# Score steps over two banks, a norm scale by feature, and a per-operation schedule in a two-layer attention kernel

## The edit

- A score step (`mx`, `ex`) now holds both halves and writes two banks, with the four products alternating between the halves. All score steps share three pairs of banks. VectorE's maximum and ScalarE's exp read 1024 elements per partition at once. There are three probability buffers in place of two.
- The two value products of a pair of groups go to one bank, which is one of two that all dense products use as well. One transpose, one reciprocal, one multiplication and one transpose back follow where there were two of the first three.
- Norms 0, 2, 3 and 4 leave out scale and shift by token; ScalarE applies them by feature (two activations, scale and bias per partition) when it evacuates the transposed tensor, in full float32, and VectorE makes the high and the low part with two copies and a subtraction. The residual of the first block is scaled apart on GpSimd.
- FF2 is four steps of 8 matmuls that add up in one bank, in place of one step of 32.
- The split products order their twelve matmuls over both halves of a bank (high part of the moving operand first).
- The warm matmuls write to the bank that the step behind them uses, after the wait for that bank; there is no bank of their own. Their number comes from the new schedule.
- `merge` is replaced by `order_ops`: every operation of every engine is an item of its own, with needs, units that it takes and gives (bank pairs, banks, buffers), costs, a tail and a table of bonuses.
- GpSimd fills one key stack at the start, some buffers are shared otherwise, and semaphore waits that are already known to be past are left out.

```diff
-PSUM_MAX, PSUM_EXP = 2, 2
+BANK_PAIRS, BANK_ONES = 3, 2
+PROBS_BUFS = 3
...
-        dense_ps = ps("dense_ps", [P, 2, 2, S])
-        max_ps = ps("max_ps", [P, PSUM_MAX, 2, S])
-        exp_ps = ps("exp_ps", [P, PSUM_EXP, 2, S])
-        pv_ps = ps("pv_ps", [P, 1, 2 * S])
-        warm_ps = ps("warm_ps", [P, 4, P])
+        pair_ps = ps("pair_ps", [P, BANK_PAIRS, 2, 2, S])
+        one_ps = ps("one_ps", [P, BANK_ONES, 2, S])
...
                     elif is_score(step):
-                        bank_ = score_bank(step)
...
+                        if l == 1:
+                            for h in range(HALVES):
+                                nc.tensor.matmul(pair[:, h], ident_bf[:], bias.to_broadcast([P, 2, S]), start=True, stop=False)
                         for k in range(2):
-                            mm = score_product(step, bank_, k)
-                        mm.then_inc((max_full if kind == "max" else exp_full).sem, 1)
+                            for h in range(HALVES):
+                                r = slice(HROWS * h, HROWS * h + HROWS)
+                                mm = nc.tensor.matmul(pair[:, h, k], left[r, s, slot + k, P * t:P * t + P],
+                                                      right[r, s, slot + k], start=(l != 1), stop=(l != 1 or k == 1))
+                        mm.then_inc(full.sem, 1)
...
+                    if is_score(step):
+                        pair = pair_ps[:, UNIT["pair", step]]
+                        before = PREVIOUS["pair", step]
+                        if before:
+                            if not past("pe", taken(before).sem, taken(before).after(before)):
+                                pe.wait_ge(taken(before).sem, taken(before).after(before))
+                        warm(pair[:, 0], WARMERS[step])
...
                         for t in range(TT):
-                            for k in range(NF):
+                            for k in range(2 * c, 2 * c + 2):
                                 mm = nc.tensor.matmul(d[:, t], hid[:, k, P * t:P * t + P], ff2_w[:, l, k],
-                                                      start=(k == 0), stop=(k == NF - 1))
+                                                      start=(k == t == 0), stop=(k == NF - 1), skip_group_check=True)
...
+                    elif kind == "mx":
...
+                        nc.vector.tensor_reduce(found, pair_ps[:, UNIT["pair", step]], AX.X, ALU.max
+                                                ).then_inc(taken(step).sem, 1)
...
+                    elif kind == "pt":
...
+                        nc.vector.transpose(pv_t[:, s], one_ps[:, UNIT["one", step]].rearrange("p g q -> p (g q)")
+                                            ).then_inc(evac(step).sem, 2)
...
                     elif kind == "th":
-                        act.wait_ge(dense_full.sem, dense_full.after(step))
-                        nc.scalar.activation(hT[:, s, 0], d, ACT.Copy).then_inc(ev, 1)
...
+                        for f in range(FT):
+                            g, b = (FT * (l + n * len(SIDES)) + f for n in range(2))
+                            nc.scalar.activation(h_full[:, s, f], d[:, f], ACT.Identity, bias=side_col[:, b:b + 1],
+                                                 scale=side_col[:, g:g + 1]).then_inc(ev, 1)
...
+                    elif kind == "hl":
...
+                            last = nc.vector.tensor_copy(hT[:, s, 0, f], h_full[:, s, f])
...
+                        nc.vector.tensor_tensor(hT[:, s, 1], h_full[:, s], hT[:, s, 0].bitcast(F32), ALU.subtract
+                                                ).then_inc(h_lo.sem, 1)
...
+                                last = nc.vector.tensor_scalar(hx[:, s, t], y[:, s, t], mv[:, s, t, 0:1],
+                                                               rstd[:, s, t:t + 1], ALU.subtract, ALU.mult)
```

More of the change, by code:

```diff
@@ L66 @@
 SPLIT_OF = {n: f"qkv{n[1]}" for n in QKV}
-PSUM_MAX, PSUM_EXP = 2, 2
+BANK_PAIRS, BANK_ONES = 3, 2
+PROBS_BUFS = 3
+SIDES = (0, 2, 3, 4)
 WARM_US, WARM_SHARE, WARM_MOST, WARM_FIRST = 0.22, 0.55, 40, 7
[L74 to L91, removed]
@@ L117, in cost @@
[L117 to L126, removed]
@@ L129, in needed @@
[L129 to L183, removed]
@@ L311, in maxima @@
-def maxima(l, s, meanwhile=()):
-    first, second = ([("max", l, s, hs, t, sp, h) for sp in range(2) for t in range(TT) for h in range(HALVES)]
-                     for hs in range(2))
-    return (first + [("ng", l, s, 0)] + second[:NM_AT] + [("nm", l, s, 0)] + list(meanwhile) + second[NM_AT:]
-            + [("ng", l, s, 1), ("nm", l, s, 1)])
-def exps(s):
-    return [("exp", l, s, g, kt, h) for l in range(3) for g in range(GROUPS) for kt in range(TT) for h in range(HALVES)]
-def products(l, s):
-    return [step for f in range(FT) for step in (("pv", l, s, 2 * f), ("pv", l, s, 2 * f + 1), ("oc", l, s, f))]
@@ L348, in attentions @@
-def attentions(s):
-    return (products(0, s) + [("rows", 1, s)] + products(1, s)
-            + [("rows", 2, s), ("k", 2, s), ("stk", 2, s), ("v", 2, s)] + products(2, s))
-def side(s):
-    return [("v0", 0, s), ("rx", 0, s)]
-WEIGHTS = [("split", n, 0, i) for n in SPLITS for i in range(PIECES[n[:3]])]
-LOADS = [("load", n, 0) for n in AFTER]
-FIXED = [("mk", 0, 0), ("fill", 0, 1), ("m1", 0, 0), ("fold", 0, 0)]
-STEPS, PLACED = merge([lane(0), exps(0), attentions(0), lane(1), exps(1), attentions(1), side(0), side(1),
-                       LOADS, WEIGHTS, FIXED])
@@ new lines, with order_ops, tail_of, stage @@
+DMA_OF = {(kind, l, s, r): "sync" for kind in ("stq", "stk") for l in range(3) for s in range(LANES) for r in range(3)}
+DMA_OF.update({("stk", 0, s, r): "scalar" for s in range(LANES) for r in range(3)})
+COUNTS = {"pair": BANK_PAIRS, "one": BANK_ONES, "probs": PROBS_BUFS, "qT": 1, "kT": 1, **{f"hid{c}": 1 for c in range(NF // 2)}}
+def order_ops(ops, bonus, jitter=None):
+    after = {}
+    for x, (_, needs, _, _, _) in ops.items():
+        for y in needs:
+            after.setdefault(y[:2], []).append((x, y[2] if len(y) > 2 else 0.0))
+    tail = {}
+    def tail_of(x):
+        stack = [x]
+        while stack:
+            y = stack[-1]
+            if y in tail:
+                stack.pop()
+                continue
+            left = [z for z, _ in after.get(y, ()) if z not in tail]
+            if left:
+                stack.extend(left)
+                continue
+            us, _, _, _, lands = ops[y]
+            tail[y] = us + TAIL_US[y[0]] + lands + HOP + max([tail[z] - early for z, early in after.get(y, ())], default=0.0)
+            stack.pop()
+        return tail[x]
+    def stage(step):
+        kind, l = step[0], step[1]
+        if kind in ("ff1", "ff2") or kind in ("th", "hl") and l in (0, 3) or kind in ("ls", "lr", "lz", "ln", "rs"):
+            return 3 + ((l > 2) if kind not in ("ff1", "ff2") else l)
+        return l
+    rank, number = {}, {x: n for n, x in enumerate(ops)}
+    for x in ops:
+        engine, step = x
+        lane = step[2]
+        rank[x] = (tail_of(x) + bonus.get(("lane", lane), 0) + bonus.get((stage(step), lane), 0) * (step[0] not in ("load", "split"))
+                   + bonus.get(step[0], 0) + bonus.get((engine, step[0]), 0) + (jitter or {}).get(x, 0.0))
+    waiting = {x: len(v[1]) for x, v in ops.items()}
+    ready = {}
+    done, free = {}, dict(FREE_AT)
+    units = {k: [0.0] * n for k, n in COUNTS.items()}
+    order = {e: [] for e in FREE_AT}
+    unit_of = {}
+    pool = {e: set() for e in FREE_AT}
+    for x, n in waiting.items():
+        if not n:
+            pool[x[0]].add(x)
+            ready[x] = LANDS.get(x, 0.0)
+    left = len(ops)
+    mode = None
+    while left:
+        best = None
+        for e, xs in pool.items():
+            if not xs:
+                continue
+            heads = []
+            for x in xs:
+                at = max(free[e], ready[x])
+                for n, take in enumerate(ops[x][2]):
+                    at = max(at, min(units[take[0]]) - (ops[x][0] if n else 0.0))
+                if at < float("inf"):
+                    heads.append((at, x))
+            if not heads:
+                continue
+            first = min(at for at, _ in heads)
+            if best is None or first < best[0]:
+                best = (first, e, heads)
+        if best is None:
+            return None
+        first, e, heads = best
+        window = bonus.get(("window", e), 0.3)
+        at, x = max((h for h in heads if h[0] <= first + window), key=lambda h: (rank[h[1]] - h[0], -number[h[1]]))
+        us, needs, takes, gives, lands = ops[x]
+        for take in takes:
+            times = units[take[0]]
+            n = min(range(len(times)), key=lambda n: times[n])
+            times[n] = float("inf")
+            unit_of[take] = n
+        if e == "tensor":
+            now = 64 if x[1][0] in ("mx", "ex") else 32 if x[1][0] == "pv" else 128
+            if mode != now:
+                us = us + 0.1
+            mode = now
```

(144 more changed lines are left out.)

917 lines of the change are left out of this document (500 added, 417 removed), and 3 rows, old and new, of the table COST.

## The program it belongs to

```python
# x, ctx: (16, 256, 256); 16 heads of 16; FF = 1024
# block 0: x = layernorm(attention(q=x, k=ctx, v=ctx) @ w_out + b_out + x)      (16x16 weights per head, key mask)
#          x = layernorm(relu(x @ w_ff1 + b1) @ w_ff2 + b2 + x)
# block 1: h = layernorm(x, ln1);  x = x + mha(h, h, h, tgt_mask) @ wo + bo     (256x256 weights, mask 256x256)
#          h = layernorm(x, ln2);  x = x + mha(h, ctx, ctx) @ wo + bo           (no mask)
#          h = layernorm(x, ln3);  x = x + relu(h @ ff_w1 + b1) @ ff_w2 + b2
def mha(...):
    scores = jnp.einsum('bqhd,bkhd->bhqk', Q, K) / np.sqrt(HEAD_DIM)
    scores = jnp.where(mask, scores, -jnp.inf)
    attn = jax.nn.softmax(scores, axis=-1)
    return jnp.einsum('bhqk,bkhd->bqhd', attn, V).reshape(Bq, Tq, C) @ wo + bo
```

## Baseline

| what | us |
|---|---|
| measured time, median of 3 (295.13 to 305.39) | 303.36 |
| span of the profiled execution, its slowest core | 293.0 |
| spans of all cores | 277.3 to 293.0 |
| TensorE busy, of it warm matmuls | 269.8, 47.3 |
| TensorE weight loads busy | 169.1 |
| VectorE busy | 152.6 |
| ScalarE busy | 94.6 |
| GpSimd busy | 69.1 |

### Profiler output for the unedited kernel

One profiled execution on the slowest core, in us unless ns is written; L12 is line 12 of the kernel. 1 busy time (PEld: TensorE's weight loads), 2 busy tenths in 40 slices (PEclk: granted clock), 3 DMA queues, 4 the chain that ended last, 5 costly groups with the idle time before them and its releaser, 6 DMA issues.

```text
span 293.0 us, 4098 instructions; the slowest of 8 cores (277.3 to 293.0 us)
## 1 busy us (share of the span) xinstructions
PE 269.8 (92%) x1562; PEld 169.1 (58%) x1562; DVE 152.6 (52%) x347; ACT 94.6 (32%) x174; POOL 69.1 (24%) x124
## 2 busy tenths in 40 slices
PE   5989899999999959699999999999899899899995
PEld 2445455459878636264344475557464455479884
DVE  2379976362582865534023666427984781634300
ACT  5600665364040302000323305452035622642130
POOL 2334770165658484000000003003000000302100
PEclk9999999899999988955558999999997995999999
DMA  7786419002300622700000002003111000000000
GB/s 170 269 296 149 142 59 365 21 7 86 148 3 0 243 115 84 280 0 0 4 0 0 0 9 107 4 4 148 69 57 56 3 2 0 4 0 2 36 0 36
DMA packets 8978, 21.83 MB, mean 75 GB/s; under 512 B 1196, under 2 KB 1580, under 8 KB 8704
## 3 DMA queue, kind: packets, MB, share of 16 engines
q0 software_dynamic: 2160, 9.90, 10.3%
q1 hardware_dynamic: 5648, 9.84, 9.4%
q10 hardware_dynamic: 1152, 1.85, 2.0%
HBM read 11.23 MB, written 0.52 MB: 40 GB/s over the span
## 4 chain that ended last, share of the span: by engine, by line
PE 82%; DVE 7%; DMA 4%; ACT 4%; issue 2%; SPq 1%; POOL 0%; ACTq 0%; DVEq 0%
PE dense_ps L989 14%; PE exp_ps L1033 12%; PE max_ps L1033 11%; PE warm_ps L1050 10%; PE dense_ps L1145 10%; PE pv_ps L1166 9%; PE dense_ps L1126 4%; PE exp_ps L1020 4%; PE max_ps L1020 3%; DVE m_tok L895 3%; ACT probs L805 3%; DMA q_stack<-qT 2%; DMA hid<-in_xT 2%; PE dense_ps L1116 1%; PE dense_ps L1089 1%
## 5 line engine op out<-in xcount | busy, mean ns | idle before, releaser
L895 DVE TENSOR_REDUCE m_tok<-max_ps 128x2 f32<-128x512 f32 x96 | 63.7, 685 | 27.2 <-PE max_ps L1033 26.0
L805 ACT ACTIVATE probs<-exp_ps 128x512 f32<-128x512 f32 x96 | 54.9, 596 | 69.2 <-PE exp_ps L1033 67.4
L1033 PE MATMUL max_ps<-k_stack,q_stack 64*128 64x256 f32 x192 | 46.1, 345 | 4.0 <-DVE m_tok L895 3.9
L1033 PE MATMUL exp_ps<-q_stack,k_stack 64*128 64x256 f32 x192 | 44.6, 345 | 3.5 <-ACT probs L805 3.4
L1050 PE MATMUL warm_ps<-warm_in 128*128 128x512 bf16 x137 | 47.3, 413 | 0.0
L1033 PEld LDWEIGHTS max_ps<-k_stack,q_stack 64*128 64x128 f32 x192 | 28.0, 199 | 27.6 <-issue 13.9
L708 POOL TENSOR_SCALAR vare<-mv 128x2 f32<-128x2 f32 x10 | 2.5, 248 | 171.8 <-DVE mv L956 171.8
L1033 PEld LDWEIGHTS exp_ps<-q_stack,k_stack 64*128 64x128 f32 x192 | 27.4, 199 | 23.2 <-issue 14.2
L941 DVE TENSOR_TENSOR y<-dense_ps,res 128x512 f32<-128x512 f32 x10 | 6.9, 692 | 44.3 <-PE dense_ps L1126 19.6
L1145 PE MATMUL dense_ps<-ff_w,hid 128*128 128x256 f32 x128 | 28.4, 380 | 1.1 <-ACT hid L793 1.1
L1166 PE MATMUL pv_ps<-probs,v_ones 128*32 128x256 f32 x384 | 28.7, 421 | 0.7 <-DVE pv_t L921 0.3
(11 more groups left out here) (88 smaller groups left out, 267.2 us busy)
## 6 DMA issues: line engine op xcount, KB each, us to landing
q_stack<-qT SPq DMA_DIRECT2D x18, 256.0 KB, 2.5
k_stack<-kT SPq DMA_DIRECT2D x12, 256.0 KB, 2.5
ff_w<-in_ff POOLq DMA_DIRECT2D x4, 512.0 KB, 4.4
ff_w<-in_ff POOLq DMA_DIRECT2D x2, 1024.0 KB, 7.0
k_stack<-ctxT ACTq DMA_DIRECT2D x6, 256.0 KB, 3.3
ff_w<-in_qkv POOLq DMA_DIRECT2D x2, 768.0 KB, 7.2
row<-in_rows POOLq DMA_DIRECT2D x1, 896.0 KB, 4.8
row<-in_rows POOLq DMA_DIRECT2D x1, 768.0 KB, 6.6
```

The source lines that it names most:

```text
L805: nc.scalar.activation(probs[:, use % 2, 4 * h + 2 * kt:4 * h + 2 * kt + 2], exp_ps[:, BANK[step]], ACT.Exp, scale=HD ** -0.5).then_inc(pr ...
L895: nc.vector.tensor_reduce(m_tok[:, s, hs, t, c:c + 2], max_ps[:, BANK[step]], AX.X, ALU.max).then_inc(max_taken.sem, 1)
L1033: return nc.tensor.matmul(bank_[:, k], left[r, s, slot, P * t:P * t + P], right[r, s, slot], start=(l != 1), stop=(l != 1 or k == 1))
```

## Expected

The prediction took TensorE to bound the kernel. From 303 us it took off 34 us of score-product saving, added 8 us given back, and took off 8 us for the list schedule: 269 us, range 250 to 290.

## Measured

The changed kernel takes 240.18 us (median of 5, 237.7 to 240.79), the kernel before 298.64 us in the runs beside it (median of 5, 294.45 to 305.39). The ratio is taken from fast runs alone, as executions of both kernels have a faster and a slower state, and it stands for some 54 us.

What follows compares the result with a forecast made beforehand.

Steps and rivals of the forecast that it cites:

- TensorE bounds the kernel: Whole kernel: TensorE busy 269.8 of 293.0 us, against 152.6 for VectorE and 94.6 for ScalarE.
- Four score products of both halves take 0.48 us, so 45 us of busy time go: Score products: issued together, alternating between array rows 0-63 and 64-127, 96 pairs hold 46 us instead of 90.7.
- 34 us of the saving kept, 8 us given back to VectorE: net 26 us: Score stages: three quarters of 45 us stand on the chain; later warm matmuls and VectorE as next limit return about 8.
- The list schedule returns perhaps 8 us: Order of work: with FF2's first matmul no longer behind one long block, perhaps 8 us of idle time and warm matmuls return.
- Evacuations of 1024 elements in 1.2 and 1.05 us: VectorE and ScalarE score evacuations: half as many, twice as long, saving 8 us and 7 us of engine time.
- The clock as the way to the other side: TensorE with less real work may get granted clock 0.58 in two or three more stages, ending at 315 us; slower: 0.10.

## Afterwards

### Why the prediction was right on the direction and 29 us short

The forecast was 269 us, 250 to 290, for a kernel that took 240.18 us against 298.64 us before (ratio 0.8154, 0.8059 to 0.8249). By the ratio the gain is some 54 us, by the medians 58. Its main cause has two parts. Score steps over both halves of the array nearly halve TensorE's time for the scores (90.7 to 47.5 us), and a new order of the work, with three shared bank pairs, keeps TensorE supplied so that the time is not lost again in waits. With all the new steps but the old order the kernel took 273.09 us (ratio 0.9418, 21 us under the 294.32 us of the kernel before in the runs beside it); the new order, with the warm matmuls that follow from it, took it from there to 240.18 us, 33 us, the larger part. With the new order but two bank pairs in place of three it took 270.37 us. With the pairing alone in the old kernel it took 302.71 us, slower than without it (ratio 1.035).

The forecast started from 303 us, the median of three runs. With two runs more the median was 298.64 us, and the ratio puts the start at some 294.5 us, so 5 to 9 of the 29 us are the start and no term of the change.

Point by point:

- **TensorE bounds the kernel.** Right. It was busy 92% of the span, and its busy time fell from 269.8 to 208.1 us.
- **Four score products of both halves take 0.48 us, so 45 us of busy time go.** Right in size: 43 us went, and four in a row take 0.43 us. The two halves do run at the same time: two products are in flight from the start of such a group, where a group of one half has one. But they need not be issued in turn for that, as the prediction had it; the 0.48 us were themselves read from groups that the kernel before issues half by half. With the products of the changed kernel issued half by half it took 238.69 us, and groups of 4, 8 and 12 took the same 0.43, 0.67 and 0.91 us. Two products of one half alone took 0.43 us before as well, and 0.24 us right behind another group; four of both halves take the same 0.43 and 0.24 us. The difference of about 0.2 us is paid once per group, next to work of another shape. The Trainium skill, "TensorEngine Tiling (Array Packing)", Key Properties, says that changing the tiling mode drains the engine; the 0.43 us of a group alone among full-array matmuls, against 0.24 us for each four more behind it, agree with that.
- **34 us of the saving kept, 8 us given back to VectorE: net 26 us.** The net was near, the reason wrong. New steps in the old order saved 21 us by the medians (294.32 to 273.09 us), 17 us by the ratio of 0.9418, and 12 us on the middle cores (279 to 267 us). VectorE's speed did not bind in the changed kernel: with each evacuation split in two again, which kept VectorE busy 3.3 us longer in all (144.0 against 140.7 us), it took 240.11 us. In the old order the time went to waits for banks and for work that the order brought too late: TensorE was idle 50.5 us there, 11.6 us of them ahead of value products that waited for exps while ScalarE was busy 32% of the span, against 27.8 us in the new order.
- **The list schedule returns perhaps 8 us.** This is the step that failed. It was the last term of the sum, taken without a row behind it, and it measured 33 us, of which 23 us are idle time of TensorE and most of the rest warm matmuls (46.8 us in the old order, 30.5 us in the new). The rows of before could not price it by themselves, since TensorE was busy 269.8 of 293.0 us: on a full engine order seems worth little. The sum should have asked what the order is worth after the steps have been made shorter; then 50.5 us of idle time are there to be filled (81% busy, not 92%). The depth of the shared pairs was no term of the sum at all; taking one away cost 30 us.
- **Evacuations of 1024 elements in 1.2 and 1.05 us.** Right (1213 and 1023 ns), and worth nothing in time: with evacuations of 512 elements the kernel took 240.11 us. The Trainium skill, "TensorEngine Tiling (Array Packing)", PSUM Bottleneck, says that the evacuation may become the limit after a fourfold speedup of TensorE. Here products of half the time met a limit of another kind, banks and not engine time: with the pairing alone in the old kernel TensorE waited 28.0 us for maxima and exps whose engines were busy 50% and 30% of the span.
- **The clock as the way to the other side.** It did not come so, although the concern was sound. From 105 to 225 us the clock is 1.00 in the new kernel, where core 2 before had 0.87 in two of three stretches. Where filler was taken away the clock went down, to about 0.87 in the old kernel with 58 warm matmuls fewer (298.36 us, ratio 1.0158), and so it did with the pairing alone in the old kernel (0.88 and 0.89 in the middle of the dies) and with two bank pairs (0.94 and 0.92). In the old order, with 150 warm matmuls, it stayed at 0.97 although TensorE was idle for 50.5 us. Before, one core had spent a stretch at 0.58 and ended 14 us behind the middle ones; after, the slowest is 1 to 2 us behind. That is about 12 of the 57 us between the profiled spans, and the forecast had counted it only as a danger.

What stays open is how much of the 33 us belongs to which choice of the new order. It was priced as a whole, against one other order, which by its gaps also had 150 warm matmuls in place of 81; up to 16 us may be those. Nor is it shown that the order and the third bank pair need each other: taking either away cost some 30 us, and no run of the new steps took both away. The norm scale by feature, the paired value banks and the chunked FF2 were not taken apart either; together with the score steps, in the old order, they make the 21 us.

### What to carry to other kernels

When a change shortens steps on the engine that bounds the kernel and also changes the order of the work, price the order on the kernel with the short steps, not on the profile before: a full engine hides what its order costs. A faster producer may need deeper buffers at once: with one bank pair less the kernel here was 30 us slower. Count the banks that one step takes, and keep at least one step's worth ahead of each consumer, or the saving turns into waits and then into a lower clock. Put matmuls that use one half of the array's rows next to those of the other half, so that they run at the same time; their order inside the group did not matter here, while each group apart cost about 0.2 us.

### What the runs showed of the hardware that had not been expected

- Score products of 64 rows in groups of 4, 8 and 12 take 0.43, 0.67 and 0.91 us whether the halves alternate or not. A group of two of one half took 0.43 us as well.
- Issued half by half, the two halves still run at the same time: two products are in flight from the start of a group, where a group of one half has one. In the kernel before, whose second product of each half raises a semaphore and whose first does not, the two first products start ahead of both second ones (7 ns apart, the others 0.22 us later).
- Leaving 58 warm matmuls out (19 us of 47.3 us of busy time; 28.6 us were left) made the kernel 1.6% slower (0.2% to 2.9%), and lowered the granted clock of the middle cores from about 0.95 to about 0.87.
- A maximum over two banks takes 1213 ns and two over one bank 678 ns each, but the group's busy time differs only by 2.9 us over 48 steps (59.4 and 56.5): back to back, two cost 0.06 us more than one.
